# Reordering the work around batch 0's second normalisation in an attention and expert-layer kernel

## The diff under test

The calls stay the same but for five fewer `keep_warm` matmuls ahead of z's transposes; their order changes on four engines. GpSimd lowers the first half of slot 2 before it tests the counts of batch 1. ScalarE copies batch 3's scores and the transposed z before two of the high parts. VectorE takes `score_stats(2)` and z at once behind the residual, and moves `low_z(0)` between the two low halves of slot 1. TensorE runs `up(0, 0)` before the sum of batch 1's hits.

```diff
@@ GpSimd
             norm2(0)
             lower_gate()
+            lower_up(2, 0)
             find_hits(1)
-            lower_up(2, 0)
             lower_up(2, 1)
@@ ScalarE
             upper_up(2, 0)
+            copy_scores(3)
+            high_z(0)
             upper_up(2, 1)
             upper_up(3, 0)
-            copy_scores(3)
-            high_z(0)
             upper_down(0)
@@ VectorE
             residual1(0)
+            score_stats(2)
+            norm2_first()
             lower_up(1, 0)
+            count_above(1)
+            low_z(0)
             lower_up(1, 1)
-            count_above(1)
-            norm2_first()
             drop_above(1)
             take_near(1, 0)
-            low_z(0)
-            score_stats(2)
             take_near(1, 1)
             lower_up(3, 0)
             gate_values(0, 0)
@@ TensorE
             transpose_masked(0)
-            keep_warm(20)
+            keep_warm(15)
             transpose_z(0)
-            keep_warm(1)
+            keep_warm(2)
+            up(0, 0)
             sum_hits(1)
-            keep_warm(1)
-            up(0, 0)
             up(0, 1)
```

## What the kernel has to compute

```python
x = x + _L0_xattn_ref(ctx_512, _layernorm(x, axis=-1), Wq, Wk, gamma_raw)
x = x + _L0_ffn_ref(_layernorm(x, axis=-1), gate_w, w1, w2, w3, ws1, ws2, ws3)

def _L0_ffn_ref(x, ...):
    ...
    h = jnp.einsum('td,eid->eti', xf, w1)
    g = jax.nn.silu(h) * jnp.einsum('td,eid->eti', xf, w3)
    eo = jnp.einsum('eti,edi->etd', g, w2)
    ...
    y = jnp.einsum('etd,te->td', eo, comb)
    z = jax.nn.silu(xf @ ws1.T) * (xf @ ws3.T) @ ws2.T
    return (y + z).reshape(shape)
```

## Where the time went without the edit

| | |
|---|---|
| median of 3 executions | 112.89 us (112.68 to 113.33) |
| span of the profiled execution | 111.6 us (no device time of its own is listed for it) |
| busy: TensorE / VectorE / ScalarE / GpSimd | 95% / 75% / 55% / 63% |
| chain that ended last | PE 82%, DVE 9%, POOL 4% |
| lines of the chain | PE L1409 (`up`) 45%, PE L1437 (`down_tile`) 23% |

### Profiler output for the unedited kernel

One profiled execution on the slowest core, in us unless ns is written; L12 is line 12 of the kernel. 1 busy time (PEld: TensorE's weight loads), 2 busy tenths in 40 slices (PEclk: granted clock), 3 DMA queues, 4 the chain that ended last, 5 costly groups with the idle time before them and its releaser, 6 DMA issues.

```text
span 111.6 us, 2558 instructions
## 1 busy us (share of the span) xinstructions
PE 106.3 (95%) x844; PEld 103.3 (93%) x844; DVE 83.6 (75%) x276; ACT 61.0 (55%) x155; POOL 70.7 (63%) x141
## 2 busy tenths in 40 slices
PE   6999879999999999999999999999999999999990
PEld 6788679979999989999999999999999999999990
DVE  6657989999899959989649989962967757256631
ACT  4139999999797769932399043135525060043400
POOL 4008678889989889968899738663190550374600
PEclk9999999999999999999999999999999999999999
DMA  1699996000000065000003602002900038220002
GB/s 37 174 358 302 301 382 205 9 0 0 0 3 6 3 164 211 0 9 0 0 3 134 251 0 94 0 3 59 311 15 3 0 103 285 91 94 0 0 6 94
DMA packets 8159, 10.35 MB, mean 93 GB/s; under 512 B 1936, under 2 KB 6544, under 8 KB 8144
## 3 DMA queue, kind: packets, MB, share of 16 engines
q1 hardware_dynamic: 7776, 10.13, 28.0%
q10 hardware_dynamic: 368, 0.04, 0.3%
HBM read 9.09 MB, written 1.08 MB: 91 GB/s over the span
## 4 chain that ended last, share of the span: by engine, by line
PE 82%; DVE 9%; POOL 4%; issue 2%; DVEq 0%; POOLq 0%
PE ps_h L1409 23%; PE ps_u L1409 22%; PE ps_y L1437 20%; PE ps_a L1437 3%; PE ps_c L1356 3%; PE ps_u L1282 3%; PE ps_b L1339 2%; PE ps_a L1327 1%; PE ps_c L1298 1%; PE ps_h L1291 1%; PE ps_h L1376 1%; DVE ps_y L895 1%; DVE up_lo L859 1%; DVE base L1042 1%; PE ps_y L1298 1%
## 5 line engine op out<-in xcount | busy, mean ns | idle before, releaser
L452 POOL TENSOR_TENSOR gc<-prod,weights 128x512 f32<-128x512 f32 x16 | 26.1, 1641 | 18.4 <-DMA weights<-gates 10.2
L1437 PE MATMUL ps_y<-dn_hi,g_hi 128*128 128x256 f32 x63 | 18.0, 286 | 0.0
L699 ACT ACTIVATE sil<-ps_h 128x512 f32<-128x512 f32 (+1 forms) x20 | 10.7, 546 | 13.4 <-PE ps_h L1409 13.4
L1437 PE MATMUL ps_y<-dn_hi,g_lo 128*128 128x256 f32 x63 | 17.7, 281 | 0.0
L1437 PE MATMUL ps_y<-dn_lo,g_hi 128*128 128x256 f32 x63 | 17.7, 281 | 0.0
L710 ACT ACTIVATE g_hi<-gc 128x512 fp32r<-128x512 f32 x16 | 9.6, 628 | 12.9 <-POOL gc L452 12.9
L1138 DVE TENSOR_TENSOR g_lo<-gc,g_hi 128x512 fp32r<-128x512 f32 x16 | 13.3, 844 | 3.8 <-ACT g_hi L710 3.6
L1282 PE MATMUL ps_u<-ones 128*128 128x128 f32 x100 | 14.5, 297 | 1.0 <-POOL ones L457 1.0
L1282 PEld LDWEIGHTS ps_u<-ones 128*128 128x128 f32 x100 | 13.9, 211 | 1.5 <-POOL ones L457 1.0
L1409 PE MATMUL ps_h<-z_hi,up_hi 128*128 128x256 f32 x70 | 14.6, 290 | 0.0
L1409 PE MATMUL ps_h<-z_lo,up_hi 128*128 128x256 f32 x70 | 14.1, 283 | 0.0
(11 more groups left out here) (210 smaller groups left out, 251.2 us busy)
## 6 DMA issues: line engine op xcount, KB each, us to landing
weights<-gates SPq DMA_DIRECT2D x8, 512.0 KB, 4.8
x_sb<-in_x SPq DMA_DIRECT2D x4, 256.0 KB, 5.8
up_raw<-in_w1t SPq DMA_DIRECT2D x4, 256.0 KB, 6.1
up_raw<-in_w3t SPq DMA_DIRECT2D x4, 256.0 KB, 6.3
dn_raw<-in_w2t SPq DMA_DIRECT2D x4, 256.0 KB, 6.6
out_x<-fin SPq DMA_DIRECT2D x3, 256.0 KB, 2.1
out_x<-fin SPq DMA_DIRECT2D x2, 128.0 KB, 1.7
ctx_sb<-in_ctxT SPq DMA_DIRECT2D x1, 192.0 KB, 4.5
```

The costliest lines, as they stand in the source:

```text
L452: nc.gpsimd.tensor_tensor(gc[k % 2][:, :].rearrange("p (n t q) -> p n t q", n=2, t=T), prod[s][:, :].rearrange("p (n t q) -> p n t q", n=2 ...
L699: nc.scalar.activation(sil[i % 2][:, :w], ps_h[i % 2][:, :w], ACT.Silu).then_inc(silu_ready, 1)
L1437: last = nc.tensor.matmul(dst[:, t * D:(t + 1) * D], g[s][:, tok], w[:, e, :], start=(s == 0 and first and m == 0), stop=(s == SLOTS - 1 a ...
```

## Timing with the edit

The edit cost 1.2% of the run time.

The changed kernel takes 114.24 us against 112.89 us, the median of 13 executions of each: 1.0121 times the time before (95% interval 1.0092 to 1.0150), slower by about 1.35 us. Ratios and intervals here compare executions in the faster of two states, so a ratio need not be the quotient of the two medians beside it.

What follows compares the result with a forecast made beforehand. It took an unbroken row of TensorE matmuls from 25 us to bound the kernel; slot 2, waiting for `gs`, starts 0.35 us later, so 112.89 + 0.35 gives about 113.2 us, range 112.6 to 113.8.

Steps and rivals of the forecast that it cites:

- the same work ahead of slot 0's product in another order: VectorE, full from 21 us on, does unchanged work ahead of `gs`, only reordered, and gains an idle stretch of 0.54 us.
- its idle stretch alone: VectorE between score_stats(2), ending at about 21.86, and z at 22.40: 0.54 us lost, moving `gs` from 28.99 to 29.53.
- a gain on GpSimd: GpSimd's variance, started at 21.27, takes about 0.3 us, against 0.54 beside a VectorE subtraction.
- z can start sooner: On VectorE, z starts at about 22.40 us, not 23.05, with rs there at about 22.3.
- The first up-projection gained from it: On TensorE, batch 0's first up-projection could move from 24.96 to about 24.3 us.
- The earlier start does turn into a wait at slot 2: On TensorE, the 0.6 us won ahead become a wait for `gs` at slot 2's up-projection.
- The way in which a lag comes through: `gs` ends at 29.53, slot 2 starts at about 29.57, plus 0.11 us: 0.35 us later, carried to the end.
- 0.04 was forecast: From the end of `gs` at 29.53 to slot 2's start on TensorE at about 29.57.
- 0.11 us was forecast for this: Slot 2's first matmul pair on TensorE, out of a stall, takes 0.51 us against 0.40.
- The prediction's own way to a slower end: z starts at 23.05 again, VectorE falls 1.19 us behind, slot 2 starts 1.0 us late: 113.9 us; slower overall 0.26.
- a slow normalisation on GpSimd: In the slower case, GpSimd's normalisation is no shorter than before, so z starts at 23.05 again.

## Afterwards

### Why the prediction was wrong

**The main cause.** The change costs 1.35 us (114.24 us against 112.89 us), most of it because GpSimd's subtraction for slot 2 (`lower_up(2, 0)`), issued at once, runs while VectorE writes z, and one tile of z stands still until it is done: 1.36 us instead of 0.40. With that subtraction held until z was written, and all else of the change left in, the kernel took 112.89 us against 112.74 us for the kernel before, measured again beside it (ratio 1.0010, 0.9967 to 1.0053); with only the subtraction moved, in the old order of all other engines, it took 113.69 us (1.0082, 1.0041 to 1.0123). On the Trainium skill's page "SBUF — State Buffer", section "Who interferes with whom", VectorE and GpSimd share a pair of ports as an exclusive lock, held for a whole instruction by whichever starts first, and a `tensor_scalar` without an accumulator is among the operations that can take it. The trace agrees: the held tile of z ended 0.16 us behind the subtraction, and in the run with the subtraction alone moved, where it began 0.01 us ahead of z, it was z's first tile that stood still.

**The step that failed.** The prediction took VectorE to do the same work ahead of slot 0's product in another order, in the same time. It followed the moved calls of VectorE and ScalarE, and said nothing of the moved GpSimd call and of what it would run beside. So z's two tiles stayed at 0.73 us, their time in a place where GpSimd ran only small operations beside them, and VectorE's lag at slot 0's product came out as its idle stretch alone, 0.54 us, or 0.35 us at the end (113.2 us). Measured were 1.30 us: about 0.38 us idle, less than forecast, and 0.96 us in z, which was missing.

**The trace of before had the sign of it.** The variance took 0.54 us beside a VectorE subtraction and 0.22 us in a quiet place, and the prediction used just this difference for a gain on GpSimd. That the two engines get in each other's way was read in one direction only; the same row, turned round, asks what VectorE meets where the GpSimd work is moved to.

**What held.** z can start sooner: 3.07 us behind the residual sum instead of 3.80. The first up-projection gained from it only without the overlap: it started 0.71 us sooner with the subtraction held, and 0.22 us later in the change. The earlier start does turn into a wait at slot 2, which waits for slot 0's product: in the change TensorE stood 0.30 us there, and with GpSimd's two calls put back, where the first up-projection started 0.72 us sooner, 0.75 us. The way in which a lag comes through held too: 1.30 us less 0.34 us of room, plus 0.10 us from the product's end to slot 2's first matmul (0.04 was forecast; 0.10 too with the subtraction held and with the calls put back), gives 1.06 us, by which slot 2 started later; its first pair of matmuls then took 0.48 us instead of 0.40 (0.11 us was forecast for this), 1.14 us in all, of the 1.18 us by which the final sum came later. VectorE's idle stretch alone costs less than forecast: with the subtraction held, slot 0's product came 0.37 us later than before, slot 2 0.13 us later, and the final sum 0.29 us later, not all of which can be put down to the idle stretch. The prediction's own way to a slower end (VectorE 1.19 us behind, 113.9 us, just above its range of 112.6 to 113.8) had nearly the right lag by luck, from another cause: a slow normalisation on GpSimd, which did not happen, as the power that gives the inverse deviation took 0.71 us.

**What stays open.** Which order would be faster was not found. With GpSimd's calls put back the time stayed at 114.07 us (four executions, ratio 1.0105, 1.0015 to 1.0194); in its trace another pair of subtractions met, and VectorE's took 1.12 us instead of 0.67. With the subtraction held and slot 0's product made sooner the time was 113.26 us (1.0033, 0.9989 to 1.0077), no gain that can be told.

### What to carry to other kernels

Before moving a GpSimd operation, list the VectorE operations that will run beside it in the new place, and look in the traces at hand which of their kinds have stood still beside GpSimd; price those as if they had to wait for the whole GpSimd operation. Here they were the scaling from SBUF to SBUF and operations with two inputs in SBUF. The profile shows such a wait as a longer busy time, not as idle time, so compare an operation's least and greatest durations. Where the VectorE operation is the next link of the chain and GpSimd's is not, hold GpSimd's back by a semaphore: here one wait left 0.1% of the 1.2% that the change had cost (interval -0.3% to 0.5%). Undoing an order moves all that follows it on that engine, so a wait that takes the one overlap away is the cleaner experiment.

### What the runs showed of the hardware

Which VectorE operations stood still beside a GpSimd operation: a tile of z (scaling from SBUF to SBUF, 1.36 us instead of 0.40), a subtraction with both operands in SBUF (1.12 instead of 0.67) and even a pick of 16 elements from two inputs in SBUF (1.22 us; 0.21 in a quiet place). Which did not: in the kernel before, score statistics and top-8 searches, with one input in SBUF, took 0.41 us a tile inside GpSimd's two subtractions for slot 2 (24.09 to 26.63 us); and counting above a pivot, with its result in PSUM and an accumulator, took 0.48 us inside GpSimd's 1.66 us subtraction in the version with that subtraction held (0.47 us in the change, with GpSimd idle):
```profile
22.60 0.48 DVE L896 TENSOR_SCALAR_CACHE_REDUCE ps_y<-scores,pivot 128x256 f32<-128x256 f32 x1
```
The Trainium skill's page "SBUF — State Buffer", section "Who interferes with whom", sorts them this way: an operation with two SBUF inputs contends with a GpSimd operation that reads SBUF, and the form of `tensor_scalar` that also writes out its accumulator is not among those that can take the shared ports. The traces agree, with these numbers.

The microsecond at the start was not expected either. Batch 0's first score matmuls, before and after:
```profile
5.22 1.19 PE L1298 MATMUL ps_c<-qkT 128*128 128x256 f32 x2 [0.18 <-DVE qkT L864]
6.20 1.06 PE L1298 MATMUL ps_y<-qkT 128*128 128x256 f32 x2
```
```profile
5.12 0.67 PE L1298 MATMUL ps_c<-qkT 128*128 128x256 f32 x2 [0.18 <-DVE qkT L864]
5.63 0.59 PE L1298 MATMUL ps_y<-qkT 128*128 128x256 f32 x2
```
The granted clock reads 1.00 in both, and the instructions up to there are the same. In the six profiled executions of this study these two pairs took 1.26, 1.31, 1.40, 1.68, 2.07 and 2.25 us together, and the residual sum started at 18.21, 18.27, 18.32, 18.60, 18.97 and 19.25 us, in the same order: nearly all of the microsecond is lost in these matmuls. Why they are slower in some executions is not shown.
